# Adding the residual stream to an output projection: a vector add replaced by identity matmuls and a ScalarE copy

## The diff under test

The projection's PSUM accumulation starts with a product of the identity and the residual rows, so PSUM holds the finished sum. A copy on ScalarE takes it to `h_all`, where a VectorE addition did so before. The first copy stands in ScalarE's step 3 and the second in its step 5; the additions stood in VectorE's steps 4 and 5. For the last chunk both stand behind all the steps.

```diff
@@ ScalarE
+                def sum_out(c, pair):
+                    k, uses = post_use(c, f"OUT{pair}")
+                    act.wait_ge(filled[k], uses + 1)
+                    h = h_all[:, c * TPC + 2 * pair:c * TPC + 2 * pair + 2, :]
+                    nc.scalar.activation(h, work[k][:, 0:2 * D].rearrange("p (a d) -> p a d", a=2), ACT.Copy)\
+                        .then_inc(freed[k], 1)
@@ ScalarE, scan_chunk, after the decays of step n
+                        if begun and n == 3:
+                            sum_out(c - 1, 0)
                         if not more and n == 3:
                             nc.scalar.activation(gres[:, s, :, :], gres[:, s, :, :], ACT.Silu).then_inc(silu_done, 1)
                             nc.scalar.preload_act_table_set(EXP_LN)
                         if most and n == 5:
                             norm_rows(c + 2)
+                        if begun and n == 5:
+                            sum_out(c - 1, 1)
@@ ScalarE, behind the last chunk
+                for pair in range(TPC // 2):
+                    sum_out(NCH - 1, pair)
                 post_norm_rows(NCH - 1)
@@ TensorE, project_out
                     for i in range(2):
                         t = (2 * pair + i) * P
+                        nc.tensor.matmul(work[k][:, i * D:(i + 1) * D], ident[:, :],
+                                         h_all[:, c * TPC + 2 * pair + i, :], start=True, stop=False)
                         for m in range(MT):
                             mm = nc.tensor.matmul(work[k][:, i * D:(i + 1) * D], yg[:, m, t:t + P],
-                                                  w_out_sb[:, m, :], start=(m == 0), stop=(m == MT - 1))
+                                                  w_out_sb[:, m, :], start=False, stop=(m == MT - 1))
@@ VectorE
-                def add_out(c, pair):
-                    k, uses = post_use(c, f"OUT{pair}")
-                    dve.wait_ge(filled[k], uses + 1)
-                    h = h_all[:, bass.ds(c * TPC + 2 * pair, 2), :]
-                    nc.vector.tensor_tensor(h, h, work[k][:, 0:2 * D].rearrange("p (a d) -> p a d", a=2),
-                                            ALU.add).then_inc(freed[k], 1)
@@ VectorE, scan_chunk
-                            if n in (4, 5):
-                                add_out(c - 1, n - 4)
@@ VectorE, behind the last chunk
-                for pair in range(TPC // 2):
-                    add_out(NCH - 1, pair)
                 post_norm_first(NCH - 1)
```

## What the kernel has to compute

```python
h = one_hot(x) @ W                                   # 4096 x 192, f32
# Mamba: inner width 384, 16 states, convolution of 4 taps
z = layernorm(layernorm(h))
xin, res = split(z @ in_proj_w.T)
xin = silu(conv(xin) + conv_b)
dt, B, C = split(xin @ x_proj_w.T)
delta = softplus(dt @ dt_proj_w.T + dt_proj_b)
state[t] = exp(delta[t] * A) * state[t-1] + delta[t] * B[t] * xin[t]     # for each of 16 states
y = (state @ C + xin * D) * silu(res)
h = h + y @ out_proj_w.T                             # the addition that the change is about
# experts, on layernorm(h)
t = layernorm(layernorm(h))
out = h + layernorm(h) + sum over the top 2 experts of gate * (silu(t @ w1[e]) @ w2[e])
```

## Baseline

| | before |
|---|---|
| median of 3 executions | 1261.57 us |
| the profiled execution, its own time | 1261.28 us |
| span of the profile | 1259.5 us |
| mean granted TensorE clock | 0.941 of full speed |
| TensorE busy | 1121.9 us (89%) |
| VectorE busy | 842.8 us (67%) |
| ScalarE busy | 654.9 us (52%) |
| GpSimd busy | 703.4 us (56%) |

### Its profile

The page is one execution under the profiler, slowest core; times in us unless marked ns, Lnnn a source line. Parts: engine busy times, 40 slices in busy tenths (PEclk is TensorE's granted clock), DMA queues, the critical chain, the costliest instruction groups (busy, mean ns, idle before and its releaser), DMA issues. The chain is left out here.

```text
span 1259.5 us, 14328 instructions
## 1 busy us (share of the span) xinstructions
PE 1121.9 (89%) x4536; PEld 646.9 (51%) x4536; DVE 842.8 (67%) x1285; ACT 654.9 (52%) x1112; POOL 703.4 (56%) x347
## 2 busy tenths in 40 slices
PE   9898889889889899889889977777999999999995
PEld 3342334334434334335334333334478898889885
DVE  5578899999999989999999999993301111111011
ACT  3646637746846946856765764441034444344441
POOL 6654656667777667777666766765213333332333
PEclk9988889999999989999998987888899999999998
DMA  2110311321231141141141132109377877787772
GB/s 67 49 34 34 96 39 41 78 69 61 75 86 63 39 102 67 50 107 60 47 113 51 53 92 78 60 37 198 108 179 183 204 173 182 184 201 174 190 185 22
DMA packets 97802, 123.67 MB, mean 98 GB/s; under 512 B 9970, under 2 KB 86210, under 8 KB 97728
## 3 DMA queue, kind: packets, MB, share of 16 engines
q1 hardware_dynamic: 80736, 98.19, 27.9%
q0 software_dynamic: 16992, 24.58, 10.4%
HBM read 92.87 MB, written 21.98 MB: 91 GB/s over the span
## 5 line engine op out<-in xcount | busy, mean ns | idle before, releaser
L487 POOL TENSOR_TENSOR hc<-hst,c_bc 128x1536 f32<-128x1536 f32 x128 | 443.0, 3461 | 240.2 <-DVE hst L1241 240.0
L942 PE MATMUL y_ps<-hc,ident 128*128 128x512 f32 x768 | 393.4, 652 | 5.7 <-POOL hc L487 5.7
L942 PEld LDWEIGHTS y_ps<-hc,ident 128*128 128x128 f32 x768 | 153.2, 207 | 193.4 <-issue 183.5
L1538 POOL DMA_INDIRECT out<-ys,token x72 | 111.0, 1542 | 238.9 <-DVE ys L1662 114.8
L696 ACT ACTIVATE decay_ps<-delta,a_neg 128x512 f32<-128x512 f32 x256 | 170.0, 683 | 113.0 <-DVE hst L1241 112.6
L1256 DVE TENSOR_TENSOR dbu<-du,b_bc 128x1536 f32<-128x1536 f32 x128 | 221.3, 1729 | 9.9 <-PE b_bc L926 9.8
L1662 DVE TENSOR_SCALAR ys<-yp,gate_c 128x192 f32<-128x192 f32 x72 | 27.2, 414 | 296.2 <-PE yp L1628 296.2
L1555 ACT ACTIVATE xp<-tr,affine 128x256 f32<-128x256 f32 (+3 forms) x160 | 77.5, 536 | 210.3 <-PE tr L1593 209.8
L1611 PE MATMUL hp<-xp,w_sb 64*128 64x256 f32 (+1 forms) x1440 | 152.9, 364 | 13.9 <-ACT hid L1572 9.6
L1241 DVE TENSOR_TENSOR_SCAN hst<-decay_ps,h_last,dbu 128x512 f32<-128x512 f32 x128 | 155.6, 1256 | 0.8 <-ACT decay_ps L696 0.8
L1241 DVE TENSOR_TENSOR_SCAN hst<-decay_ps,dbu 128x512 f32<-128x512 f32 x128 | 148.2, 1199 | 11.3 <-ACT decay_ps L696 11.2
(11 more groups left out here) (187 smaller groups left out, 1135.4 us busy)
## 6 DMA issues: line engine op xcount, KB each, us to landing
c_bc<-c_scratch SPq DMA_DIRECT2D x64, 512.0 KB, 3.6
w_sb<-w SPq DMA_DIRECT2D x40, 576.0 KB, 5.5
w_sb<-w SPq DMA_DIRECT2D x40, 288.0 KB, 4.1
w_sb<-w SPq DMA_DIRECT2D x40, 192.0 KB, 4.0
xt<-lists SPq DMA_DIRECT2D x32, 197.0 KB, 4.9
du<-sp_one POOLq DMA_DIRECT2D x7, 768.0 KB, 8.2
delta<-du POOLq DMA_DIRECT2D x7, 768.0 KB, 5.8
lists<-pad SPq DMA_DIRECT2D x8, 591.0 KB, 11.2
```

What stands on the lines that cost most here:

```text
L487: nc.gpsimd.tensor_tensor(hc[:, n % HS, :, :], hst[:, n % 2, :, :], c_bc[:, (n // CG) % 2, n % CG:n % CG + 1, :].broadcast_to([P, MT, CH]) ...
L942: mm = nc.tensor.matmul(y_ps[:, m, :], ident[:, :], hc[:, n % HS, m, :], start=False, stop=(n == N - 1))
L1538: nc.gpsimd.indirect_dma_start(out, bass.IndirectOffsetOnAxis(token[:, j % 4, t:t + 1], 0), ys[:, j % 4, t, :], None, bounds_check=TOK - 1 ...
```

## Expected

VectorE was taken to set the pace in the chunks. Per chunk 4.9 + 2.9 - 1.1 = 6.7 us, 47 us over seven; 1261.6 + 47 + 1.5 at the end = 1310 us, range 1294 to 1322.

## On the chip

The kernel now needs 3.9% more time.

| | before | after |
|---|---|---|
| median | 1260.8 us (4 runs, 1257.73 to 1262.25) | 1310.09 us (4 runs, 1303.98 to 1314.84) |
| ratio after / before, 95% interval | | 1.0392 [1.0341, 1.0442] |
| profiled execution, its own time / span | 1261.28 / 1259.5 us | 1314.84 / 1313.0 us |
| VectorE busy | 842.8 us | 835.3 us |
| ScalarE busy | 654.9 us | 659.8 us |

The kernel became 49 us slower, with 7.5 us less work on VectorE. TensorE's busy time grew most, by 24.0 us, which is under half of the loss; so the waits are looked at next.

The account below looks back on a forecast made before the run.

Parts of the forecast that it names:

- VectorE sets the pace, and the additions taken from it are a gain on the path: In the chunks VectorE is busy 97.81 of 100 us; two additions fewer save 1.1 us per chunk, 8.8 over eight.
- the other side: Later VectorE slack absorbs ScalarE's waits, or the projection comes earlier; only removed additions count: 1253 us; faster had chance 0.03.
- The first copy holds up the decays of step 4: ScalarE's first copy waits for the projection ahead of step 4's decays; VectorE begins step 4 4.9 us late per chunk.
- The block behind them makes step 5 late by another 2.9 us: ScalarE's fixed 6.15 us block behind step 4's decays runs later, delaying VectorE's step 5 by 2.9 us per chunk.
- The copy of step 5 should cost nothing: ScalarE's second copy comes behind work that its buffer does not hold up: no cost.
- I take the last chunk as the same size: The last of seven chunks, whose Silu lies in step 3, loses as much as the others: 6.7 us net.
- such a lower clock: TensorE's idle gaps may lower its clock and lengthen the projection a little; no size given.
- The end pays its eight more instructions, 1.5 us: The last projection, behind all steps, gains nothing from VectorE and pays eight more instructions, about 1.5 us.

## Review

### Why the prediction was right, and which sizes were off

The prediction was 1310 us, range 1294 to 1322, and slower with chance 0.93; 1310.09 us was measured. The direction and the mechanism were right. Some of the sizes were not, and they cancelled in part: that the median met the forecast to the microsecond is luck.

The main cause, as measured: ScalarE's copy of the first half of the projection stands in its step 3, ahead of the decays of step 4, and waits there for TensorE. In six chunks VectorE then waits 4.77 to 6.24 us at step 4 and, because a fixed block of ScalarE's work (two Silus and two table loads) follows those decays, 2.62 to 2.97 us at step 5; in the last chunk it is one wait of 8.93 us. The wait alone, put into the kernel before without any of the new work, took the time from 1261.35 to 1305.51 us; all of the new work with the first copy moved to step 5 took it to 1255.52 us.

- "VectorE sets the pace, and the additions taken from it are a gain on the path." Right. The kernel with the copies in step 5 is 5.8 us faster than before; seven chunks' additions are 7.7 us. The 8.8 us that the prediction first gave for eight chunks, and used again for the other side, counts the eighth too, whose additions come behind all the steps; its sum rightly used seven. The Trainium skill (Perfetto Trace Analysis, section Optimizing Scalar/DVE Operations) says that where VectorE is saturated, moving work to ScalarE may make sense. Here the same move gave 0.9957 of the time before, or 1.0392, by where in ScalarE's program the copy stood.
- "The first copy holds up the decays of step 4: 4.9 us per chunk." The mechanism was right and the size too small: over six chunks it was 4.77 to 6.24 us, 5.59 us on average. The forecast was worked out from one chunk, that around 389 us of the kernel before and 404 us of the kernel after, and of the six it is the one in which TensorE is soonest: in the profile after, it comes to the projection there 0.8 us after VectorE wants the decays (403.76 and 402.99 us). Two chunks later it comes 1.7 us after (618.39 and 616.66 us); it was busy without a gap in the 15 us before, so it is its own earlier products that keep it. The trace of the kernel before already showed this: in the chunk of the forecast TensorE began the projection 0.85 us after VectorE began step 4, in the other five 1.52 to 2.23 us after it. The latest of them, VectorE's step 4 and the projection:

```profile
687.35 2.31 DVE L1241 TENSOR_TENSOR_SCAN hst<-decay_ps,dbu 128x512 f32<-128x512 f32 x2
...
689.58 2.12 PE L914 MATMUL work<-w_out_sb,sp_one 128*128 128x192 f32 x12
```

  Taken chunk by chunk, the forecast's own working gives 5.7 us on average (an estimate: 4.9 us with each chunk's own distance in place of 0.85 us). The Trainium skill (Trainium Architecture — The Big Picture, section Inside one NeuronCore) says that each engine runs its own instruction stream and meets the others only at semaphores. The trace agrees: ScalarE stood still for 10.23 us in front of a copy of 0.49 us, with decays behind it whose last PSUM buffer VectorE's scans had freed 6.4 us before the copy began.
- "The block behind them makes step 5 late by another 2.9 us." Right: 2.77 us on average. The block's length, 6.15 us, was the same in the kernel after (408.78 to 414.93 us), and the slack ahead of VectorE's step 5, 0.4 us, was read from two neighbouring rows.
- "The copy of step 5 should cost nothing." Nearly right. VectorE does not wait there for a decay; in the last chunk it is idle for 0.47 us just as that copy ends.
- "I take the last chunk as the same size." This step missed. 4.9 and 2.9 us were to come, 7.8 us; it was one wait of 8.93 us. TensorE made the projection in 4.40 us in place of 2.8, at a granted clock of 0.61, that is mostly at 1.2 GHz. It had been idle for 2.16 us shortly before, waiting for VectorE's `dbu`. The prediction spoke of such a lower clock and gave it no time.
- "The end pays its eight more instructions, 1.5 us." Nearly: from the last gating (VectorE's product with `silu(res)`) to the first statistics of the layernorm behind it, 7.94 us in place of 6.70, so 1.24 us.
- The prediction took no account of the 2.2 us that VectorE already waited for decays in the chunks of the kernel before. Against the sum of 48.4 us this is 2.2 us less; the waits at step 4 are 4.1 us more than forecast, the last chunk 1.1 more, the waits at step 5 0.8 less and the end 0.3 less.
- The way to the other side, that later slack takes the waits up, did not come: VectorE has no slack behind step 5 in which to catch up, and the chunks' 56.9 us of new waits come back as 50.2 us of time, the additions taken off.

Sum of what was measured in the profile: six times 5.59 and 2.77 us, and 8.93 us, is 59.1 us; before, 2.2 us of such waits; 7.7 us of additions saved; 1.24 us at the end. That gives 50.4 us. The profiled run, the longest of the four, is 53.6 us above its counterpart of before: VectorE's busy time in the chunks fell by 6.5 us, not 7.7, and 2.0 us came outside them (0.4 before the first gating, 1.6 behind the end counted above). The medians are 49 us apart.

What stays open: the new kernel's runs spread over 11 us (1303.98 to 1314.84) where those of the other kernels spread over 1 to 8. No experiment looks for the reason. The 5.8 us gained with the copies in step 5 are more than its waits leave: 7.7 us less 2.6 (waits for decays, 4.8 in place of 2.2), 1.7 (waits for the copies) and 1.2 at the end is 2.2 us. Its profiled run, 6.0 us under its own median, has 3.4 us less before the first gating, where VectorE waited 1.3 us in place of 4.8 for the spread of B, and in its chunks VectorE's waits for TensorE's other products are 9.2 us in place of 15.5; no run tells whether either belongs to the change.

### What to carry to other kernels

Moving work to a less busy engine moves its wait as well. On an engine that works in order, ask of each instruction put in: when is its input ready, and who needs what stands behind it? Here ScalarE was busy about half of the time and the copy took 0.49 us, yet its place was worth 55 us: 1310.09 us with it in step 3, 1255.08 at the end of step 4, 1255.52 in step 5. A block of fixed length behind the delayed instruction (here 6.15 us with two table loads) carries the delay on to the next step; look for it before counting only the first wait.

### What the runs showed of the hardware

TensorE's granted clock fell after pauses in its work. In the chunk around 404 us of the kernel after, the first half of the projection ran straight after other products, in 2.8 us at a granted clock of 1.00 (2.4 GHz). The second half came after 2.82 us of idleness, with one product of 0.39 us between, and took 4.4 us at 0.61, mostly at 1.2 GHz. These are the windows view's lines of the kernel after for both halves (stretch, length, busy times of TensorE, its weight loads, VectorE, ScalarE and GpSimd, the clock, DMA):

```profile
403.70:406.60 2.90, 2.90 (x18) 2.82 (x18) 0.00 (x0) 0.04 (x1) 2.80 (x1) 1.00 0.00 0
412.10:416.50 4.40, 4.40 (x18) 4.40 (x18) 1.78 (x2) 4.37 (x6) 3.27 (x1) 0.61 0.00 0
```

So a wait on one engine made a third one slower: VectorE's pause left TensorE without work, and the next projection took 1.6 us longer. In this chunk nobody waited for that half; in the last chunk the first half was slow in the same way (4.40 us at 0.61, after 2.16 us of idleness), and ScalarE waited for it.

The same shows over the whole kernel. With nothing but ScalarE's wait added to the kernel before (second line; the first is the kernel before), the same 4536 matmul instructions kept TensorE busy for 20.9 us longer, at a mean granted clock of 0.926 in place of 0.941.

```profile
PE 1121.9 (89%) x4536; PEld 646.9 (51%) x4536; DVE 842.8 (67%) x1285; ACT 654.9 (52%) x1112; POOL 703.4 (56%) x347
PE 1142.8 (88%) x4536; PEld 652.2 (50%) x4536; DVE 843.3 (65%) x1285; ACT 653.3 (50%) x1112; POOL 704.1 (54%) x347
```

A switch of ScalarE's table took 1.28 us here: the load began 0.02 us after the instruction before it ended, and the Silu 0.01 us after the load ended. The Trainium skill (ScalarE: Activation LUTs, section What ACT_TABLE_LOAD costs) gives 1283 ns for the load and about 1380 ns for a drain, together 2.66 us. The load agrees (1283 ns in each of the seven chunks with this block), but no drain shows in these rows, ahead of the load or behind it, so here a switch is counted at 1.28 us and not at 2.66.
